# A second set of tiles for the last Mamba unit but one, rates outside the scan's ring, and attention head by head

## What was changed

1. Unit 6 gets tiles of its own for delta, delta times x and the sum (`dl6`, `du6`, `ya6`), picked by `dls[u]`, `dus[u]`, `yas[u]`. They lie over memory of the encoder's attention tiles, so their first writes wait for the last attention product (`at` at 2*GROUPS). The other tiles of phase 2 are laid out anew behind them, and the fourth raw expert tile `raw3` comes last; its load moves behind the slot loads that follow the last unit.
2. The rates work in `ab` (two halves of `px` and two parts of `pT`, both of the unit's input) instead of the scan's ring. The load of the next unit's `px` now waits until the rates of the unit before have read it (`m5` at 8u). The rates are streams of their own with `rates_at(u)`: `UNIT[u]`, but 2630.0 for unit 7.
3. Tables: the input of unit 7 is due 50 earlier (`PRE[7]` 2590.64 to 2540.0), those of units 3 and 5 later (by 26.25 and 60.09), `STEP[7]` is 2.2 instead of 3.64, and eleven other constants move by up to 0.68.
4. `kvm` is laid out head by head: 16 columns of products and the sum, 17 for each head. It is made by three instructions instead of four, and the division's last step is one instruction of 128x256 instead of two of 128x128.

```diff
-UNIT = (510.45, 829.39, 1168.77, 1527.12, 1852.95, 2208.16, 2544.61, 2701.82)
-STEP = (4.5, 4.5, 4.1, 4.5, 4.38, 4.5, 2.2, 3.64)
-PRE = (439.76, 681.85, 1108.66, 1365.81, 1785.49, 2024.16, 2480.86, 2590.64)
+UNIT = (510.45, 829.39, 1168.77, 1527.12, 1852.95, 2208.16, 2544.61, 2701.16)
+RATES = 2630.0
+STEP = (4.5, 4.5, 4.1, 4.5, 4.38, 4.5, 2.2, 2.2)
+PRE = (439.76, 681.85, 1108.66, 1392.06, 1785.49, 2084.25, 2480.86, 2540.0)
...
+        with ExitStack() as late:
+            other = [sbt(late, name, [128, 4, 512]) for name in ("dl6", "du6", "ya6")]
+        dls, dus, yas = [[x] * LATE + [y, x] for x, y in zip((dl, du, ya), other)]
+        ab = [px[:, 2 * c:2 * c + 2, :].rearrange("p t d -> p (t d)") for c in range(2)] + [pT[:, c, :] for c in range(2)]
...
                     for c in range(2):
-                        v.tensor_tensor(kvm[:, c, 0:128], kv_ps[:, c * 129:c * 129 + 128], C["bmask"][:], ALU.mult)
-                        ins = v.tensor_scalar(kvm[:, c, 128:136], C["hmask"][:], kv_ps[:, c * 129 + 128:c * 129 + 129],
-                                              None, ALU.mult)
-                    ins.then_inc(S("kvm"), 1)
+                        v.tensor_tensor(by_head(kvm[:, c, :])[:, :, 0:16],
+                                        kv_ps[:, c * 129:c * 129 + 128].rearrange("p (h m) -> p h m", h=8),
+                                        C["bmask"].rearrange("p (h m) -> p h m", h=8), ALU.mult)
+                    sums = kv_ps[:, 0:258].rearrange("p (c m) -> p c m", c=2)[:, :, 128:129].broadcast_to([128, 2, 8])
+                    v.tensor_tensor(kvm[:].rearrange("p c (h m) -> p c h m", m=17)[:, :, :, 16], sums,
+                                    C["hmask"].unsqueeze(1).broadcast_to([128, 2, 8]), ALU.mult).then_inc(S("kvm"), 1)
...
-                        for c in range(2):
-                            ins = v.tensor_tensor(xh[g][:, t, c * 128:(c + 1) * 128].rearrange("p (h m) -> p h m", h=8),
...
+                        v.tensor_tensor(xh[g][:, t, :].rearrange("p (h m) -> p h m", h=H), heads[:, :, 0:16],
+                                        z[:].unsqueeze(2).broadcast_to([128, H, 16]), ALU.mult).then_inc(S("an"), 1)
...
+            def rates():
+                for u in range(NU):
+                    for c in range(4):
+                        q = 4 * u + c
+                        yield rates_at(u) - 13.0 + 1.5 * c
+                        e.wait_ge(S("wd"), q + 1)
+                        if c == 0:
+                            e.wait_ge(S("d_bh"), 16 * (u + 1))
+                        e.activation(ab[c], where["wd", q][:], ACT.Abs, bias=C["bdt"][:, c:c + 1]).then_inc(S("ab"), 1)
...
                     if u:
-                        q.wait_ge(S("win"), 11 * (u - 1) + 2)
-                        q.wait_ge(S("d_bh"), 16 * u)
+                        q.wait_ge(S("m5"), 8 * u)
...
-                for i in range(4):
+                for i in range(3):
                     expert(i)
...
+            expert(3)
```

More of the change, by code:

```diff
@@ L191, in build @@
         wq = sbt(phase1, "wq", [128, 2, 2, 3 * D], F32R)
+        bias_a = sbt(phase1, "bias_a", [128, 3 * D], F32R)
+        eq = [sbt(phase1, f"eq{i}", [128, 512]) for i in range(2)]
+        ek = [sbt(phase1, f"ek{i}", [128, D]) for i in range(2)]
+        kp = [sbt(phase1, f"kp{i}", [128, D]) for i in range(3)]
         w1 = sbt(phase1, "w1", [128, 2, 2, FF], F32R)
@@ L343, in step_at, with rates_at @@
             return UNIT[u] + (4 * s + c) * STEP[u]
+        def rates_at(u):
+            return RATES if u == NU - 1 else UNIT[u]
         def post_at(u):
@@ L677, in unit_input @@
                     ring.give(bank, S("db"), u + 1)
-            def steps():
-                held = []
+            def rates():
                 for u in range(NU):
                     for c in range(4):
-                        yield UNIT[u] - 14.0 + 1.5 * c
+                        yield rates_at(u) - 14.0 + 1.5 * c
                         bank, freed = ring.take()
@@ L691, in steps @@
                         ring.give(bank, S("m2"), 4 * u + c + 1)
+            def steps():
+                held = []
+                for u in range(NU):
                     if u >= LATE:
@@ L705, in steps @@
                             pe.wait_ge(S("yi"), 4 * u + c + 1)
-                            pe.matmul(held[c][:], C["ident"], ya[:, c, :], start=True, stop=False,
+                            pe.matmul(held[c][:], C["ident"], yas[u][:, c, :], start=True, stop=False,
                                       skip_group_check=True)
@@ L762, in pe_program @@
                   features("tr3", ln2, lambda b, l, g: lay(b, l, BASE_F[kind(b, l)][g] + TR)), queries(), keys_values(), key_sums(),
-                  attend(), attended(), project(), feed_up(), feed_down(), *[mix(g) for g in range(4)], unit_input(), steps(), unit_output())
+                  attend(), attended(), project(), feed_up(), feed_down(), *[mix(g) for g in range(4)], unit_input(), rates(), steps(), unit_output())
             pe.wait_ge(S("rd"), 5 * NU)
@@ L1040, in unit_input, with rates @@
                         ins.then_inc(S("cv"), 1)
-            def unit_steps():
+            def rates():
                 for u in range(NU):
@@ L1104, in unit_output @@
                         v.wait_ge(S("zs"), q + 1)
[L1105 to L1106 removed]
+                        y = where["acc"][c][:] if onpe else yas[u][:, c, :]
+                        v.tensor_tensor(yas[u][:, c, :], y, zt[q % 2][:], ALU.mult).then_inc(S("gm"), 1)
                     for t in range(4):
@@ L1213, in dve_program @@
                   low_parts("tr3", lambda b, l, g: lay(b, l, BASE_F[kind(b, l)][g] + TR_DVE)), queries(), keys(), key_products(),
-                  attended(), projected(), fed(), *[group_tails(g) for g in range(4)], unit_input(), unit_steps(), unit_output())
+                  attended(), projected(), fed(), *[group_tails(g) for g in range(4)], unit_input(), rates(), unit_steps(), unit_output())
             def low_hidden(n):
@@ L1503, in unit_input, with rates @@
                     copy(dbt[:], where["wxm", u][0:96, :]).then_inc(S("db"), 1)
+            def rates():
+                for u in range(NU):
+                    for c in range(4):
[5 more added lines that the diff above has]
+                        e.activation(ab[c], where["wd", q][:], ACT.Abs, bias=C["bdt"][:, c:c + 1]).then_inc(S("ab"), 1)
+                        e.wait_ge(S("ab"), 2 * q + 1)
+                        e.activation(ab[c], ab[c], ACT.Exp, scale=-1.0).then_inc(S("ab"), 1)
+                    yield rates_at(u) - 4.0
+                    e.wait_ge(S("m5"), 8 * u + 8)
+                    for c in range(4):
+                        e.activation(dus[u][:, c, :], dus[u][:, c, :], ACT.Ln).then_inc(S("ln"), 1)
+                    for c in range(4):
+                        yield rates_at(u) - 2.0 + 0.4 * c
+                        if u == LATE:
+                            e.wait_ge(S("at"), 2 * GROUPS)
+                        elif u and c == 0:
+                            e.wait_ge(S("wou"), 4 * min(u, LATE))
+                        e.wait_ge(S("xi"), 8 * u + 4 + c + 1)
+                        copy(yas[u][:, c, :], xc[:, c, :], scale=C["dsc"][:, c:c + 1]).then_inc(S("yi"), 1)
             def unit_steps():
@@ L1536, in unit_steps @@
                             yield step_at(u, s, c) - EXP * STEP[u]
+                            if m == 0:
+                                e.wait_ge(S("made"), DECAY)
                             if s == 0:
@@ L1602, in act_program @@
                   high_parts("tr3", lambda b, l, g: lay(b, l, BASE_F[kind(b, l)][g] + TR_ACT)), queries(), keys(), attended(), feed(),
-                  *[group_tails(g) for g in range(4)], unit_input(), unit_steps(), unit_output())
+                  *[group_tails(g) for g in range(4)], unit_input(), rates(), unit_steps(), unit_output())
             def hidden(n):
```

129 lines of the change are left out of this document (52 added, 77 removed).

## The program it belongs to

```python
# encoder layer, linear attention
qp = elu(q) + 1; kp = elu(k) + 1
kv = einsum('bshd,bshm->bhmd', kp, v)
ksum = sum(kp, axis=1)
z = 1.0 / (einsum('blhd,bhd->blh', qp, ksum) + 1e-06)
attn = einsum('blhd,bhmd,blh->blhm', qp, kv, z)
...
# Mamba: 512 channels, 16 states
xc = silu(causal_conv4(x_in)); dbc = xc @ W_x
delta = softplus(dt @ W_dt + b_dt)
dA = exp(delta[..., None] * A)
h = h * dA + (delta * xc)[..., None] * B[:, None, :]   # 512 time steps
y = einsum('bds,bs->bd', h, C) + xc * D
y = y * silu(z)
```

## Where the time went without the edit

| | us |
|---|---|
| median of 3 runs | 2921.65 |
| lowest, highest | 2913.11, 2924.21 |
| the profiled execution | 2916.91 |
| its span in the trace | 2915.6 |

### Its profile

The page is one execution under the profiler, slowest core; times in us unless marked ns, Lnnn a source line. Parts: engine busy times, 40 slices in busy tenths (PEclk is TensorE's granted clock), DMA queues, the critical chain, the costliest instruction groups (busy, mean ns, idle before and its releaser), DMA issues. The chain is left out here.

```text
span 2915.6 us, 38481 instructions
## 1 busy us (share of the span) xinstructions
PE 2333.2 (80%) x12180; PEld 1885.7 (65%) x12180; DVE 1937.2 (66%) x4147; ACT 1615.8 (55%) x3645; POOL 1748.4 (60%) x1971
## 2 busy tenths in 40 slices
PE   6999997798969858879888776979788665756398
PEld 5888985686758745767777645958687432221297
DVE  4243244777587767786488667785787778789365
ACT  4555665575556655666475555756556554533243
POOL 1111133496568864995389745966598667568255
PEclk8999998899979978999899887989899776767599
DMA  4436224232323132231213332322231232313242
GB/s 153 185 142 217 85 77 144 71 94 77 100 64 103 48 119 84 70 124 56 109 34 114 103 91 64 91 83 82 78 88 37 69 125 61 98 38 87 76 152 78
DMA packets 124468, 274.78 MB, mean 94 GB/s; under 512 B 9277, under 2 KB 64189, under 8 KB 114668
## 3 DMA queue, kind: packets, MB, share of 16 engines
q1 hardware_dynamic: 120684, 264.41, 28.2%
q0 software_dynamic: 3584, 7.92, 0.7%
HBM read 216.46 MB, written 59.00 MB: 94 GB/s over the span
## 5 line engine op out<-in xcount | busy, mean ns | idle before, releaser
L1789 POOL TENSOR_TENSOR sb_sc<-sb_bc,sb_du 128x512 f32<-128x512 f32 x512 | 665.5, 1304 | 137.7 <-issue 40.1
L1802 POOL TENSOR_TENSOR sb_ya<-sb_ya,sb_sc 128x512 f32<-128x512 f32 x416 | 536.7, 1291 | 64.7 <-DVE sb_sc L1089 64.6
L579 PE MATMUL ps<-sb_w,sb_fa 128*128 128x256 f32 x2048 | 489.1, 382 | 6.1 <-ACT sb_fa L1427 5.9
L579 PEld LDWEIGHTS ps<-sb_w,sb_fa 128*128 128x128 f32 x2048 | 374.1, 192 | 49.1 <-ACT sb_fa L1427 5.3
L1546 ACT ACTIVATE ps<-sb_dl,sb_aneg 128x512 f32<-128x512 f32 x512 | 352.0, 689 | 91.1 <-DVE sb_sc L1089 82.5
L1079 DVE TENSOR_TENSOR_SCAN ps<-ps,sb_sc 128x512 f32<-128x512 f32 x256 | 313.4, 1224 | 98.5 <-ACT ps L1546 92.5
L1079 DVE TENSOR_TENSOR_SCAN ps<-ps,sb_hl,sb_sc 128x512 f32<-128x512 f32 x256 | 328.6, 1283 | 64.0 <-ACT ps L1546 61.1
L1089 DVE TENSOR_TENSOR sb_sc<-ps,sb_bc 128x512 f32<-128x512 f32 x512 | 344.1, 673 | 0.0
L1427 ACT ACTIVATE sb_fa<-ps,sb_b1n 128x256 f32<-128x256 f32 x512 | 210.8, 464 | 151.5 <-PE ps L374 151.2
L713 PE MATMUL ps<-sb_sc,sb_pack 128*128 128x512 f32 x192 | 154.7, 938 | 108.7 <-DVE sb_sc L1089 108.6
L1678 POOL TENSOR_SCALAR sb_g_rs<-sb_g_ss 128x2 f32<-128x2 f32 x148 | 31.5, 213 | 332.0 <-ACT sb_g0xh L1315 100.3
(11 more groups left out here) (375 smaller groups left out, 6167.7 us busy)
## 6 DMA issues: line engine op xcount, KB each, us to landing
sb_bc<-b_and_c SPq DMA_DIRECT2D x128, 512.0 KB, 4.9
sb_w<-w_parts SPq DMA_DIRECT2D x15, 2048.0 KB, 7.6
sb_wq<-w_qkv_parts SPq DMA_DIRECT2D x15, 1536.0 KB
sb_w<-in_w SPq DMA_DIRECT2D x16, 1024.0 KB
sb_raw<-in_mw SPq DMA_DIRECT2D x16, 1024.0 KB, 10.5
gate_z<-sb_xin SPq DMA_DIRECT2D x32, 256.0 KB, 2.1
sb_zt<-gate_z SPq DMA_DIRECT2D x32, 256.0 KB, 3.7
expert_in<-sb_bb SPq DMA_DIRECT2D x5, 1032.0 KB, 13.9
```

The costliest lines, as they stand in the source:

```text
L579: ins = pe.matmul(acc[:, v * D:(v + 1) * D], fa[i % 3][:, h * 256 + v * 128:h * 256 + (v + 1) * 128], w2[:, 2 * f + h, :], start=(f == 0 a ...
L1789: p.tensor_tensor(db[m % RING], bc[:, i % 3, 0, :], du[:, c, :], ALU.mult).then_inc(S("bm"), 1)
L1802: p.tensor_tensor(ya[:, c, :], ya[:, c, :], db[m % RING], ALU.add).then_inc(S("ad"), 1)
```

## Expected

No engine alone bounds the encoder beside a scan; DVE bounds unit 6's scan, TensorE the experts. Terms -14 - 18.3 + 19.4 - 4 = -16.9 us from 2916.9 gave 2900; range 2880 to 2923.

## Measured

The edit saved 0.94% of the run time.

The changed kernel takes 2890.8 us (2889.02 to 2894.55, five runs) where the kernel before takes 2921.65 (2910.15 to 2925.81, five runs): the ratio is 0.9906, with a 95% interval of 0.988 to 0.9933. The forecast was 2900 with a range of 2880 to 2923. Of its profiled execution the span is 2887.7 us, against 2915.6.

A forecast was written before the change was run, and what follows sets the result against it.

The forecast's parts named there:

- Masked products: Encoder attention, 16 layers: 10.0 us of holding go and one instruction of four saves 2.2, together 12.2 us of DVE.
- The rule of the Trainium skill: DVE and GpSimd share a port pair, locked per instruction; DVE needs it in two-port mode or with two SBUF inputs.
- Division: Encoder attention: one 128x256 product of 0.42 us replaces a pair of 0.49, 128 times: 9.0 us of DVE, lower end 0.
- How much passes: Encoder: 0.65, between 0.3 and 1, of 21.2 us DVE gain reaches the end: -14 us, ends -6 and -21.
- The other constants: 0: Due-time tables: the constants other than those for the moved inputs and rates were taken to change the time by 0.
- The third rival: Encoder, scans of u2 and u4: later inputs of u3 and u5 add 23.4 us, giving 2923; chance 0.13.
- The stretch between: Between the scans of units 6 and 7: unit 7's rates leave, unit 6's output stays; -18.3 us.
- The term of W_out: TensorE behind unit 6's scan: four tiles of L726, two taken as 3.49 us, so four take 7.0 us.
- Unit 6's scan: Unit 7's rates now on DVE there: 13.3 us undisturbed plus 6.1 for held ones, +19.4 us; ends 13.3 and 29.3.
- The average by the rule of the Trainium skill, 9.8: Unit 6's scan: sixteen rate instructions each wait 0.62 us for POOL, 9.8 us in all, result 4 us later; not taken.
- the head of unit 6: Start of unit 6's scan, with unit 7's input moved there: taken as 0, between up to 11 us lost and -6.
- Unit 7's scan: DVE's waits for the router's product (4.7 us) and POOL's norm (3.1) shrink: -4 us, ends -7 and 0.

The follow-up runs named there:

- e3: Kernel before with the two small L936 of the masked products written as products of two tensors, sums broadcast from PSUM; 2900.2 us (one run).
- e6: Changed kernel with its eleven small constants back at old values, the later inputs of units 3 and 5 kept; 2905.76 us, ratio 0.9952 to before.
- e9: Changed kernel with silu(z) loaded early for units 6 and 7 and unit 7's last rate pairs between unit 6's additions; 2882.88 us, ratio 0.9866 to before.
- e5: Changed kernel with RATES at 2701.16, so unit 7's rates go back behind unit 6's scan, still outside the ring; 2896.59 us (one run).

## Afterwards

### Why the prediction was right, and where it wasn't

**Range and sign.** 2890.8 lies in the range and at the edge of the forecast's own, 2890 to 2909. The gain is larger than the sum: 27.5 us for 16.9. The missing 11 us lie in the encoder; the terms of the tail are off too, but cancel. The view that decided was TensorE's waits, which put the gain at the masked products and not in the tail.

**Masked products.** Right in mechanism and size: 12.2 us of DVE forecast, 13.3 measured, every layer near 0.57. The rule of the Trainium skill that the prediction quotes and the row of L935 agreed, and e3 shows it. TensorE's wait fell by 10.6, where I said about 12.

**Division.** 9.0 us of DVE forecast; 0.49 to 0.425 is 8.3. What reaches the end isn't settled.

**How much passes.** 0.65 of 21.2 gave 14; the part alone measured 13.7. But the interval (9 to 19) allows any factor from 0.4 to 0.9, and 0.65 was a choice between 0.3 and 1, not worked out. That it hit is partly luck.

**The tables and the encoder as a whole.** -14 forecast. Measured are -25.7 between the two profiled executions, of which the changed one started u6's scan earliest of six like it; the mean of the six is 21 us ahead of the kernel before. Part 4 alone gives 13.7, and with the rest it gives some 11 more than the two apart. The step of the prediction that left this out is the adding up of parts that were each looked at alone, with "The other constants: 0" among them. e6 shows that this 0 can't be taken for granted: beside the later inputs the old constants cost 14 us. But the encoder's tables as a whole bring only some 5 us, not clear of noise, so they don't account for the 11. A likely reading is that due times keep a list in step with durations, so that old numbers leave some of part 4's gain in idle time; no run shows it. Parts 1 and 2 also take the rates of every unit out of the scan's ring, those beside the encoder too, which the prediction priced only for unit 7. No run has that alone. So where the 11 us come from stays open. The third rival, that the later inputs cost time, may be true with the old constants; in the change as it is it isn't.

**The stretch between.** -18.3 forecast, -14.2 measured, -16 as the mean of six programs with this tail (18.5 to 21.1 us). The term of W_out was mis-sized: I read eight matmuls as two tiles of 3.49 us, but a tile is eight matmuls. The 7.0 that came of it is by accident what four tiles take at the full clock (two took 3.72). They took 9.66 here and 8.7 to 10.0 in the five others with this tail, as the first of them ran at a granted clock of 0.50 after TensorE had idled; in e9 it idled less, the clock was 1.00 throughout and they took 7.15. I had no term for the clock. The fourth gate product waited another 1.8 us in this execution, and 0.5 or less in the others.

**Unit 6's scan.** +19.4 forecast, +10.9 measured, in two parts that e5 separates. The rates cost 19.7 us (163.8 against 144.1): the term of 19.4 was right. Inside it the held ones cost 4.3 us instead of 6.1. The average by the rule of the Trainium skill, 9.8, was further off, since it took POOL as working without a break, where POOL works 14.6 of the 27 us that the rates take; with that share the same working gives an estimate of 5.3. The step that failed is the head of unit 6, taken at 0: the scan without the rates is 8.8 us shorter than before, which is past the end of -6 that I had named. The feared losses there, ACT's wait for the norm and the raw expert, didn't come: ACT waited 2.8 us for the norm, and not at all for the expert.

**Unit 7's scan.** -4 forecast, +0.5 measured. The two waits fell from 7.8 to 5.2 us, but 3.2 us of waits for POOL's products came in their place.

**The tail in sum.** -2.9 forecast from these terms, -2.2 measured between the two profiled executions, 2.4 between the means of four kernels with the old tail (537.4) and six with the new (535.0), each group spreading over some 3 to 4 us. That the sum came out right is luck: one term was off by 8.5 us one way, two by 4.1 and 4.5 the other.

### What to carry to other kernels

Where DVE and GpSimd work beside each other, look at the longest of a small instruction, not at its mean: here one that took five times its median at times was held, and writing it as a product with one tensor read from PSUM freed it, which was worth more than a second set of tiles. Work moved off a gap into a stretch in which the same engine is the bound cost what it saved; look first at what the gap waits for itself, here two loads that could be issued earlier. And an order written out as a table may be fitted to durations: after a change of durations test the tables with the change and as a whole. Half of a new table beside half of the old one (e6) was 14 us slower than the new and tells nothing of what either is worth.
